# Half of the first sequence's blocks are turned by DMA instead of by TensorE

## The edit

Blocks 8 to 15 of the first sequence go the way of the second sequence's blocks: normalized and cast to `xh` by ScalarE, `xl` by GpSimd, two DMA transposes each. Three buffers for their parts lie in memory that is used for other things later or earlier (`xio`, `G[1]`, `tanh_sb`). The four pieces of `kern` are issued two x loads later, the load of `b` waits for transposes out of its buffer, and GpSimd works out the offset of block 1 ahead of the split of `va`. The loads of blocks 16 to 19 wait for GpSimd's low parts.

```diff
+DMAT = 8
+    parts_at = [nc.lookup_mloc(t).addr for t in (xio_t, G[1], tanh_sb, xin[4], xin[5])]
...
     def wait_xT(e, b):
-        if b < NTB:
+        if b < DMAT:
             e.wait_ge(v_xl, b + 1)
+        elif b < NTB:
+            e.wait_ge(t_y[(b - DMAT) % 3], 32 * ((b - DMAT) // 3 + 1))
...
+    def parts(b):
+        return (b - DMAT) % 3 if b < NTB else 3 + b % 2
+    def part_no(b):
+        return b - DMAT + 1
...
 # SyncE
         def x_transposes(b):
-            e.wait_ge(g_xl, b - NTB + 1)
-            e.wait_ge(p_f, 2 * (b - NTB) + 2)
-            e.dma_start_transpose(xT_of(xTh, b), xh[b % 2][:, :]).then_inc(t_x[b % 2], 16)
-            e.dma_start_transpose(xT_of(xTl, b), xl[b % 2][:, :]).then_inc(t_x[b % 2], 16)
+            e.wait_ge(g_xl, part_no(b))
+            if b >= NTB:
+                e.wait_ge(p_f, 2 * (b - NTB) + 2)
+            done = t_x[b % 2] if b >= NTB else t_y[parts(b)]
+            e.dma_start_transpose(xT_of(xTh, b), xh[parts(b)][:, :]).then_inc(done, 16)
+            e.dma_start_transpose(xT_of(xTl, b), xl[parts(b)][:, :]).then_inc(done, 16)
...
+        for b in range(4, 10):
             x_load(b)
...
+        kernel_load(0)
+        x_load(10)
+        kernel_load(1)
+        x_load(11)
+        kernel_load(2)
+        x_load(12)
+        kernel_load(3)
+        x_load(13)
+        x_transposes(8)
+        x_load(14)
+        x_transposes(9)
+        x_load(15)
+        x_transposes(10)
+        x_transposes(11)
+        for b in range(12, NTB):
+            x_transposes(b)
+            load_beside(e, b + 4)
...
 # TensorE
         v_and_xa(1, 1, 1)
-        x_transposes(8)
-        x_transposes(9)
         q_proj(1)
         xa_transposes(1)
-        x_transposes(10)
-        x_transposes(11)
         k_proj(1)
         q_proj(2)
-        x_transposes(12)
-        x_transposes(13)
...
-        x_transposes(14)
-        x_transposes(15)
         k_proj(2)
...
 # VectorE: x_low(8) to x_low(15) are gone from its list
...
 # ScalarE
+        normalize(6)
         q_high(0)
         xT_high(5)
-        normalize(6)
+        normalize(7)
         k_high(0)
-        normalize(7)
         xT_high(6)
+        x_high(8)
         va_high(1, 0)
         xT_high(7)
...
+        x_high(9)
         va_high(1, 1)
...
+        x_high(10)
+        x_high(11)
         q_high(1)
...
+        x_high(12)
         k_high(1)
+        x_high(13)
+        q_high(2)
+        x_high(14)
+        va_high(2, 0)
+        x_high(15)
+        va_high(2, 1)
+        e.wait_ge(t_y[2], 64)
         e.dma_start(b_st[:, :], lbst_hbm[:, :]).then_inc(ld_b, 16)
...
 # GpSimd
+        offset(1)
         e.wait_ge(ld_va, 16)
...
         inverse(4)
         inverse(5)
-        for b in range(6, NTB, 2):
-            inverse(b)
+        inverse(6)
+        inverse(8)
+        inverse(9)
+        x_low(8)
+        inverse(10)
+        x_low(9)
+        x_low(10)
+        inverse(12)
+        x_low(11)
+        x_low(12)
+        inverse(14)
+        for b in range(13, NTB):
+            x_low(b)
```

More of the change, by code:

```diff
@@ L93, in build_nc @@
     xin = [sb(f"xin{i}", [128, D], F32) for i in range(6)]
[L94 to L97, removed]
     xTh = sb("xTh", [128, NKC * S], BF16); xTl = sb("xTl", [128, NKC * S], BF16)
@@ L127, in build_nc @@
     b_st = tanh_sb
+    parts_at = [nc.lookup_mloc(t).addr for t in (xio_t, G[1], tanh_sb, xin[4], xin[5])]
+    xh = [nc.alloc_sbuf_tensor_at(f"xh{i}", [128, D], BF16, offset=at)
+          for i, at in enumerate(parts_at)]
+    xl = [nc.alloc_sbuf_tensor_at(f"xl{i}", [128, D], BF16, offset=at + 2048)
+          for i, at in enumerate(parts_at)]
     PS = ctx.enter_context(nc.psum_tensor("PS", [128, 2048], F32))
@@ L140, in build_nc @@
     ld_mask, ld_b = sem("ld_mask"), sem("ld_b")
+    t_y = [sem(f"t_y{i}") for i in range(3)]
     t_x = [sem(f"t_x{i}") for i in range(2)]
@@ L174, in build_nc @@
         sem("g_nrs"), sem("g_inv"))
-    INVERSE = [(4, 1), (5, 1)] + [(b, 2) for b in range(6, 30, 2)] + [(30, 1), (31, 1)]
+    INVERSE = [(4, 1), (5, 1), (6, 2), (8, 1), (9, 1)] + [(b, 2) for b in range(10, 30, 2)] + [
+        (30, 1), (31, 1)]
     def inverse_of(b):
@@ L246, in load_beside @@
     def load_beside(e, b):
[L248 to L251, removed]
+        e.wait_ge(g_xl, part_no(b - 4))
         e.dma_start(xin[b % 4][:, :], x_hbm[b * 128:(b + 1) * 128, :]).then_inc(ld_n[b % 4], 16)
@@ L255, in x_load @@
         def x_load(b):
-            if b >= 6:
+            if b >= DMAT + 6:
+                e.wait_ge(g_xl, part_no(b - 6))
+            elif b >= 6:
                 e.wait_ge(p_tx, b - 5)
@@ L272, in res_load @@
                 e.wait_ge(p_kb, 1)
+                e.wait_ge(t_y[0], 96)
             if b >= 2:
@@ L298, in sync_program, with kernel_load @@
         e.dma_start(G[1][:, :], wk_hbm[:, :]).then_inc(ld_wk, 16)
-        for b in range(4, NTB):
+        def kernel_load(i):
+            e.dma_start(arena[:, i * 2048:(i + 1) * 2048],
+                        kern_hbm[:, i * 2048:(i + 1) * 2048]).then_inc(ld_k[i], 16)
+        for b in range(4, 10):
             x_load(b)
[L301 to L306, removed]
+        kernel_load(0)
[15 more added lines that the diff above has]
+            load_beside(e, b + 4)
         for b in range(NTB):
@@ L369, in q_proj @@
         def q_proj(g):
+            if 1 < g < NG:
+                wait_xT(e, 4 * g)
+                wait_xT(e, 4 * g + 1)
             wait_xT(e, 4 * g + 2)
@@ L433, in scores @@
                     e.wait_ge(v_kl, (b // NTB) * NG + j + 1)
[L434 to L437, removed]
+                    if b == 0 and j == 0:
+                        e.wait_ge(v_xl, DMAT)
+                        e.wait_ge(v_is, 1)
                 else:
@@ L554, in tensor_program @@
         e.wait_ge(v_kmax, 1)
-        e.wait_ge(v_xl, 15)
+        e.wait_ge(v_xl, DMAT)
         e.matmul(PS[0:1, 0:128], kmaxc[:, :], identf[:, :], start=True, stop=True,
@@ L750, in vector_program @@
         va_low(1, 1)
-        x_low(8)
-        x_low(9)
         stats(12)
@@ L756, in vector_program @@
         xa_copy(1)
-        x_low(10)
-        x_low(11)
         stats(14)
@@ L769, in vector_program @@
         q_low(2)
-        x_low(12)
-        x_low(13)
         kernel_max(2)
@@ L774, in vector_program @@
         va_low(2, 1)
-        x_low(14)
-        x_low(15)
         kernel_max(3)
@@ L867, in x_high @@
             e.wait_ge(a_xn, b)
-            if b >= NTB + 2:
+            if b == DMAT:
+                e.wait_ge(g_val, 1)
+            elif b == DMAT + 1:
+                e.wait_ge(g_wkl, 1)
+            elif DMAT + 3 <= b < NTB:
+                e.wait_ge(t_y[parts(b)], 32 * ((b - DMAT) // 3))
+            elif NTB <= b < NTB + 2:
+                e.wait_ge(g_xl, part_no(b - 6))
+            elif b >= NTB + 2:
                 e.wait_ge(t_x[b % 2], 32 * ((b - NTB) // 2))
-            e.copy(xh[b % 2][:, :], x_row(b)[:, :]).then_inc(a_xh, 1)
+            e.copy(xh[parts(b)][:, :], x_row(b)[:, :]).then_inc(a_xh, 1)
         def q_high(g):
@@ L979, in scalar_program @@
         e.dma_start(G[0][:, :], wo_hbm[:, :]).then_inc(ld_wo, 16)
+        normalize(6)
         q_high(0)
         xT_high(5)
-        normalize(6)
+        normalize(7)
         k_high(0)
-        normalize(7)
         xT_high(6)
+        x_high(8)
         va_high(1, 0)
         xT_high(7)
-        normalize(8)
-        normalize(9)
+        x_high(9)
         va_high(1, 1)
[L991 to L994, removed]
+        x_high(10)
+        x_high(11)
         q_high(1)
[L996 to L999, removed]
+        x_high(12)
         k_high(1)
-        e.dma_start(b_st[:, :], lbst_hbm[:, :]).then_inc(ld_b, 16)
[L1002 to L1010, removed]
+        x_high(13)
[5 more added lines that the diff above has]
+        e.wait_ge(t_y[2], 64)
+        e.dma_start(b_st[:, :], lbst_hbm[:, :]).then_inc(ld_b, 16)
         k_high(2)
@@ L1083, in x_low @@
         def x_low(b):
-            e.wait_ge(a_xh, b - NTB + 1)
-            e.tensor_tensor(xl[b % 2][:, :], x_row(b)[:, :], xh[b % 2][:, :],
+            e.wait_ge(a_xh, part_no(b))
+            e.tensor_tensor(xl[parts(b)][:, :], x_row(b)[:, :], xh[parts(b)][:, :],
                             Alu.subtract).then_inc(g_xl, 1)
@@ L1124, in gpsimd_program @@
         e.tensor_tensor(va_l[:, :], va_st, va_h[:, :], Alu.subtract).then_inc(g_val, 1)
-        offset(1)
         e.wait_ge(ld_wq, 16)
```

## The computation

```python
x = L0_attn_x                      # 16 sequences x 2048 x 1024, float32
xn = _layernorm(x, axis=-1)        # no scale, no offset
q, k, v = xn @ w_q, xn @ w_k, xn @ w_v          # 1024 -> 128
A = softmax(q @ k.T / sqrt(128), axis=-1)
s = ((A @ v) * head_dim_mask) @ w_o             # 128 -> 1024
w = clip(round(kernel / scale), -8, 7) * scale  # scale = max(abs(kernel)) / 7
g = silu(xn @ w + bias + (xn @ a) @ b)          # a: 1024 x 16
return x + s * g
```

## Baseline

| | before |
|---|---|
| time, median of 3 runs | 621.84 us (620.99 to 622.26) |
| the profiled execution | 623.12 us |
| its span, slowest core | 621.5 us (the cores: 616.9 to 621.5) |
| TensorE matmul busy | 596.8 us, 96% of the span |
| VectorE busy | 382.2 us, 61% |
| ScalarE busy | 280.9 us, 45% |
| GpSimd busy | 176.1 us, 28% |
| chain that ended last | TensorE 95%, DMA 2%, VectorE 1% |

### One profiled run, no edit

How to read it: one execution, slowest core, us unless ns; L and a number is a source line. 1 busy time by engine, 2 the same in 40 slices (tenths; PEclk the granted TensorE clock), 3 DMA queues, 4 the chain that set the end, 5 groups by cost and what they waited for, 6 DMA issues and landing times.

```text
span 621.5 us, 13000 instructions; the slowest of 8 cores (616.9 to 621.5 us)
## 1 busy us (share of the span) xinstructions
PE 596.8 (96%) x4563; PEld 358.1 (58%) x4563; DVE 382.2 (61%) x606; ACT 280.9 (45%) x435; POOL 176.1 (28%) x209
## 2 busy tenths in 40 slices
PE   1799999999999999999999999999999999999996
PEld 1797656465555555565557666455555565555563
DVE  2687956766767677666754411466566665666564
ACT  2566526655355465553554521334443433334440
POOL 1732307133322434243244820001221111111203
PEclk9999999999999999999999999999999999999999
DMA  7894320569989999999897760185657767775566
GB/s 222 277 317 138 102 69 2 114 150 192 215 188 195 236 172 236 193 191 220 184 211 193 157 82 1 27 172 143 136 136 169 156 153 160 153 162 137 136 153 186
DMA packets 184430, 99.99 MB, mean 161 GB/s; under 512 B 170800, under 2 KB 170800, under 8 KB 183856
## 3 DMA queue, kind: packets, MB, share of 16 engines
q1 hardware_dynamic: 182064, 91.58, 65.5%
q10 hardware_dynamic: 2304, 7.60, 4.4%
HBM read 40.44 MB, written 16.78 MB: 92 GB/s over the span
## 4 chain that ended last, share of the span: by engine, by line
PE 95%; DMA 2%; DVE 1%; issue 0%; POOL 0%; ACT 0%; SPq 0%; DVEq 0%; ACTq 0%; POOLq 0%
PE W L461 18%; PE W L460 18%; PE W L482 4%; PE W L484 4%; PE W L483 4%; PE PS L441 4%; PE PS L442 4%; PE PS L440 4%; PE W L408 3%; PE W L409 3%; PE W L410 3%; PE PS L345 2%; PE W L353 2%; PE W L357 2%; PE W L355 2%; PE PS L353 2%
## 5 line engine op out<-in xcount | busy, mean ns | idle before, releaser
L460 PE MATMUL W<-q_sb,xTh 128*128 128x512 bf16 x512 | 194.0, 379 | 0.0
L461 PE MATMUL W<-q_sb,xTl 128*128 128x512 bf16 x512 | 194.0, 379 | 0.0
L1107 POOL TENSOR_TENSOR xio<-G,xio 128x1024 f32<-128x1024 f32 x31 | 73.1, 2357 | 304.4 <-DVE G L661 288.0
L935 ACT ACTIVATE A_sb<-PS,nmax 128x1024 f32<-128x1024 f32 x64 | 70.7, 1111 | 127.0 <-DVE nmax L688 127.0
L700 DVE TENSOR_TENSOR Al<-A_sb,Ah 128x1024 bf16<-128x1024 f32 x64 | 83.9, 1349 | 55.4 <-ACT Ah L911 55.4
L685 DVE TENSOR_REDUCE nm<-PS 128x1 f32<-128x1024 f32 x64 | 78.0, 1223 | 19.0 <-PE PS L442 17.1
L460 PEld LDWEIGHTS W<-q_sb,xTh 128*128 128x128 bf16 x512 | 50.1, 98 | 60.3
L461 PEld LDWEIGHTS W<-q_sb,xTl 128*128 128x128 bf16 x512 | 50.1, 98 | 60.3
L484 PE MATMUL W<-ATl,Vh 128*128 128x128 bf16 x496 | 84.7, 219 | 0.0
L483 PE MATMUL W<-ATh,Vl 128*128 128x128 bf16 x496 | 84.7, 219 | 0.0
L482 PE MATMUL W<-ATh,Vh 128*128 128x128 bf16 x496 | 84.7, 219 | 0.0
(11 more groups left out here) (147 smaller groups left out, 952.7 us busy)
## 6 DMA issues: line engine op xcount, KB each, us to landing
xio<-x SPq DMA_DIRECT2D x32, 512.0 KB, 4.2
y<-xio SPq DMA_DIRECT2D x31, 512.0 KB, 3.1
xin<-x SPq DMA_DIRECT2D x20, 512.0 KB, 5.6
xin<-x ACTq DMA_DIRECT2D x12, 512.0 KB, 4.4
arena<-kern SPq DMA_DIRECT2D x4, 1024.0 KB, 9.5
ATh<-Ah SPq DMA_TRANSPOSE x64, 3.8
ATl<-Al SPq DMA_TRANSPOSE x64, 3.7
xio<-va SPq DMA_DIRECT2D x1, 576.0 KB, 12.2
```

The source lines that it names most:

```text
L460: e.matmul(ps, xT_chunk(xTh, c, b), mv_, start=c == 0, stop=False)
L461: e.matmul(ps, xT_chunk(xTl, c, b), mv_, start=False, stop=False)
L935: e.activation(A_sb[:, h * 1024:(h + 1) * 1024], PS[:, h * 1024:(h + 1) * 1024], Act.Exp, bias=nmax[:, i:i + 1], scale=1.0, accum_out=asum ...
L1107: e.tensor_tensor(xio[b % 2], G[b % 2][:, :], xio[b % 2], Alu.add).then_inc(g_out, 1)
```

## Expected

TensorE bounds the kernel before the first attention. The later start of 2.5 us against 2.2 us left of 3.5 us saved by blocks 12 to 15 sums near zero; a half-speed start adds about 2 us: 623.6 us, range 621.0 to 626.0.

## On the chip

The kernel now needs 2.3% more time.

| | before | after |
|---|---|---|
| time, median | 622.05 us (4 runs) | 635.88 us (634.82 to 637.1, 4 runs) |
| ratio, 95% interval | 1 | 1.0226 (1.0201 to 1.0251) |
| span of the profiled run, slowest core | 621.5 us | 633.6 us |
| first scores matmul on that core | 104.1 us | 116.1 us |
| from there to the end | 517.4 us | 517.5 us |

The kernel became 2.3% slower, and all of it was lost before the first attention: from the first scores matmul (the first matmul of that attention) on, both profiles take the same time. (Both columns are of the slowest core of its run, core 1 before and core 2 after.) Ratios and intervals leave out executions in which a die ran at a lower granted clock; the medians are of all runs.

A forecast was written before the change was run, and what follows sets the result against it.

The forecast's parts named there:

- the half clock: TensorE, after the new wait for blocks 8 to 11: a half-speed start costs about 2 us.
- the blocks are late, and on which lists: GpSimd's fixed order of inverses and low parts brings block 11 at about 69 us; TensorE stands still some 6.5 us.
- the later start: Q projection of blocks 8 to 11: TensorE starts 2.5 us later than the 66.5 us of before.
- the first wait: TensorE before the Q projection of blocks 8 to 11: some 6.5 us, block 11 landing at about 69 us.
- the second wait: Blocks 14 and 15, behind the Q copy on ScalarE: chain about 18.2 us against TensorE's 16.9 us, another 1.3 us.
- the start: GpSimd's earlier offset of block 1 saves perhaps 0.5 us, already counted in the 54.7 us of its list.

The follow-up runs named there:

- all edits together: Changed kernel with `kern` pieces early, row parts of 14 and 15 ahead of the Q copy, and block 1's offset behind the va split; no time, expected about 624 us.

## Looking back

### Why the prediction was right in its direction and far too low in its size

**The main cause.** Taking 64 transposes from TensorE gives back 7.0 us (four pairs of blocks at 1.75 us), but blocks 8 to 15 then came too late, and TensorE stood still twice: 10.3 us in front of the Q projection of group 2 and 4.0 us in front of that of group 3, on the slowest core. Each projection then began at the half clock, which cost 2.6 and 2.8 us. 14.3 + 5.4 - 7.0 = 12.7 us; the first scores matmul came 12.0 us later on the slowest core of the one profile than on that of the other, and from there on nothing differs. On one and the same core (core 2) it came 15.7 us later: 3.4 us by which its first Q copy was late already (39.76 instead of 36.33 us), and 12.2 us from there on.

**Right: that the blocks are late, and on which lists.** The prediction said that a fixed order on GpSimd (inverse of 10 and 11, low parts of 9 and 10, inverse of 12 and 13, low part of 11) brings block 11 only at about 69 us, a wait of 6.5 us. (Its own steps add up to 68.5 us, a wait of 6.0 us; with 2.5 us for the later start its terms give 624.1 us, and the 623.6 us that it forecast comes out with 68.5 us.) With the pieces of `kern` put back early, and nothing else, that wait measured 7.1 to 7.5 us on all cores, with these same steps in the chain of waits and the queue free when block 11's low part was done. So the lists account for some 7 us of it, as far as the chain shows; no run with another order was measured.

**Wrong: the first wait.** Its step "the first transpose's issue adds 1.3 us and the second lands at the least 3.1 us later" took the queue to be free, and it let the postponed pieces of `kern` cost nothing. The wait was 10.3 us, 4.3 us over the 6.0 us of its steps: block 11's low part was done 2.0 us later (66.1 instead of 64.1 us), most of it because the inverse of 12 and 13 in front of it waited 1.4 us for block 13, which was loaded late; its transposes were issued another 1.8 us later, behind those of 9 and 10; and from there to the projection it took 0.5 us more than the 4.4 us counted. The last piece of `kern` was issued at 44.29 us, and the DMA engines were full from 40 to 80 us. In that queue block 8's transposes took 4.5 and 4.7 us to issue, which held up block 14's load and the transposes of 9 to 11 behind them on SyncE. Putting the pieces back made these issues 1.3 and 1.4 us long on the same core and took 3.1 us off its wait (2.3 us off that of the median core); the ratio to the kernel before fell from 1.0226 to 1.0189, 2.3 us. The Trainium skill's page "DMA: Bandwidth & Descriptors", section "Queues, rings and completion order", says that on each DMA engine descriptors are consumed in ring order. The trace fits that: block 13's load, issued at 47.79 us, had landed at 59.2 us, and block 8's low transpose, issued behind it on the same queue at 54.19 us, landed at 60.9 us.

**Wrong: the second wait.** The prediction let the chain of blocks 14 and 15 (Q copy, row parts `xh`, low part `xl`, two transposes) end 18.2 us after the projection of group 2 starts, against 16.9 us of TensorE's own work, a wait of 1.3 us. It was 4.0 us. TensorE's own work took 19.5 us and the chain 23.5 us. The half clock held back both by 2.6 us, TensorE and the Q copy behind which ScalarE makes the row parts, so it did not widen the wait. The other 2.7 us came on the queue of transfers, which the step again took to be free: block 15's first transpose was issued 0.7 us after the low part was ready, behind a load, its issue took 0.7 us longer than 1.3 us, and the second landed 4.4 us after its issue began instead of 3.1 us. Making those row parts ahead of the copy cut the wait to between 0 and 1.3 us on five of eight cores and to 2.6 us on two. It left 4.0 us on one, where the last transpose landed after 9.85 us, and the time of the slowest core did not improve (635.21 us, ratio 1.0229). So both the order on ScalarE and the crowded transfers make this wait; how it is shared between them was not settled, and a kernel with those loads behind the transposes was not measured.

**Too small: the half clock.** The prediction counted it once, "about 2 us", from the slow transposes at the start. (There the matmuls stand twice as far apart as later, 0.12 and 0.06 us at 144 columns, though the windows of the profile show a granted clock of 1.00.) It came twice, 5.4 us in all on the slowest core. With both waits filled by matmuls that nobody reads, the granted clock stayed at 1.00 and the kernel took 631.03 us, 0.62% or 3.9 us less: part of the 5.4 us is hidden by the second wait, since TensorE then only waits longer for blocks 14 and 15. The Trainium skill's page "TensorE: Matmul & The Clock Gate", section "What's actually happening", says that the default state is throttled and that activity releases the throttle; the granted clock of 0.60 from 70 to 80 us, behind a wait, and of 1.00 with the wait filled, agrees.

**Wrong sign: the start.** The prediction counted 0.5 us of gain from working out block 1's offset ahead of the split of va. The rows it worked from are of the slowest core of the profile before, core 1, where va landed late: the split began only at 14.27 us, and block 1's inverse deviation was ready at 12.2 us, so an earlier offset would not have held it up. On core 2 the split had begun at 10.85 us and now waited until 12.46 us for that offset; TensorE waited twice between 19 and 24 us and the granted clock was 0.83 over 20 to 30 us. The median core's first Q copy went from 36.4 to 39.1 us. Putting the offset back gave 36.9 us and a time of 632.91 us, 0.29% or 1.8 us less, with overlapping intervals.

**The sum.** The time was forecast at 623.6 us and measured at 635.88 us, 12.3 us more. The first wait was short by 3.8 us (4.3 us by its own steps), the second by 2.7 us, the half clock by 3.4 us: 9.9 us together. The rest, 2.4 us, is about the size of the start's loss; it is not settled exactly, since the slowest core of a run is not always the same one. Also open is how much of the remaining 7 us of the first wait would go if GpSimd's list were put in another order, and whether all edits together would bring the kernel below the old time: neither has a measured run.

### What to carry to other kernels

Work taken off the busiest engine is only gained if its replacement ends before that engine asks for it: count the new path step by step in the order of every list, the queue of transfers included, and price a restart at the half clock behind each wait (here 2.6 and 2.8 us behind waits of 10.3 and 4.0 us). Loads that are put off do not vanish: look at the DMA share of the stretch they leave and of the stretch they enter. Read the start on several cores, not on the slowest alone; here an edit that looked harmless on that one cost the median core over 2 us.

### What was not expected of the hardware

- The issue of one DMA transpose took 1.2 to 1.3 us of SyncE where nothing held it up, and up to 4.7 us behind a piece of `kern` and a load of x, on the slowest core; it held up what stands behind it in the list.
- The same low transpose, 128 x 1024 bf16, landed 3.1 us after its issue began at the shortest, 3.35 us behind other transposes (block 11, with the DMA engines full), 4.4 us behind a load (block 15), 6.7 us behind the last piece of `kern` and a load (block 8), and 9.85 us on one core among loads of several blocks.
- After a wait of 4.0 us TensorE ran as many matmuls at the half clock (14) as after one of 10.3 us (13).
